# Attention with values of two key tiles in one block, and 21 instead of 19 key tiles' denominators added by GpSimd

### What is the reference?

```python
qkv = jnp.einsum('bchw,oc->bohw', x, w_qkv)
q, k, v = jnp.split(qkv, 3, axis=1)
q = to_heads(q) * SCALE            # (b, 4 heads, 4096, 32)
k = to_heads(k)
v = to_heads(v)
scores = jnp.einsum('bhnd,bhmd->bhnm', q, k)
attn = jax.nn.softmax(scores, axis=-1)
out = jnp.einsum('bhnm,bhmd->bhnd', attn, v)
out = out.transpose(0, 1, 3, 2).reshape(b, HEADS * DIM_HEAD, h, w)
return jnp.einsum('bchw,oc->bohw', out, w_proj) + b_proj[None, :, None, None]
```

### Which lines change?

TensorE multiplies the values of two key tiles after the scores of every even key tile, instead of those of one key tile after the scores of each. The set of key tiles whose denominators TensorE's ones take loses tiles 7 and 9 (11 remain), and GpSimd adds these two.

```diff
-PE_TILES = [kt for kt in range(NK) if kt >= 7 and kt % 2 == 1]
+PE_TILES = [kt for kt in range(NK) if kt >= 11 and kt % 2 == 1]
 POOL_TILES = [kt for kt in range(NK) if kt not in PE_TILES]
...
-                        if kt > 0:
-                            values(t, kt - 1)
-                        elif t > 0:
-                            values(t - 1, NK - 1)
+                        if kt % 2 == 0:
+                            for old in (t * NK + kt - 2, t * NK + kt - 1):
+                                if old >= 0:
+                                    values(old // NK, old % NK)
...
                 for t in range(NQ):
                     tile(t)
+                values(NQ - 1, NK - 2)
                 values(NQ - 1, NK - 1)
```

### What does the profiler show before the change?

One profiled execution on the slowest core, in us unless ns is written; L12 is line 12 of the kernel. 1 busy time (PEld: TensorE's weight loads), 2 busy tenths in 40 slices (PEclk: granted clock), 3 DMA queues, 4 the chain that ended last, 5 costly groups with the idle time before them and its releaser, 6 DMA issues.

```text
span 7080.5 us, 126151 instructions
## 1 busy us (share of the span) xinstructions
PE 6303.0 (89%) x33824; PEld 2824.2 (40%) x33824; DVE 4937.0 (70%) x11033; ACT 3706.4 (52%) x7594; POOL 3464.0 (49%) x2021
## 2 busy tenths in 40 slices
PE   6999988996699998899669999889966999988996
PEld 1222226663122222666312222266632222226663
DVE  6777727776677772777677777277767777727776
ACT  1777764441177776444117677644411777764441
POOL 0877763331087776333107777633310777763331
PEclk6999999997599999999759999999975999999997
DMA  1000000000100000000010000000001000000000
GB/s 51 4 6 3 4 4 0 0 0 0 49 4 6 4 3 4 0 0 0 3 46 4 6 4 3 4 0 0 0 8 41 4 6 4 3 4 0 0 0 12
DMA packets 30230, 52.02 MB, mean 7 GB/s; under 512 B 11112, under 2 KB 24304, under 8 KB 27760
## 3 DMA queue, kind: packets, MB, share of 16 engines
q1 hardware_dynamic: 29808, 46.81, 2.4%
HBM read 12.96 MB, written 8.39 MB: 3 GB/s over the span
## 4 chain that ended last, share of the span: by engine, by line
PE 75%; DVE 8%; ACT 7%; issue 6%; DMA 1%; DVEq 1%; SPq 1%; POOL 0%; ACTq 0%; POOLq 0%
PE PS L488 14%; PE PS L512 13%; PE PS L464 11%; PE PS L494 5%; PE PS L583 3%; PE PS L700 3%; PE PS L614 3%; PE PS L635 3%; PE PS L611 3%; PE PS L579 2%; PE PS L616 2%; DVE SM L1093 2%; PE PS L619 2%; PE PS L604 2%; ACT AR L812 2%
## 5 line engine op out<-in xcount | busy, mean ns | idle before, releaser
L776 ACT ACTIVATE AR<-PS,SM 128x512 f32<-128x512 f32 x4096 | 2495.8, 689 | 1259.7 <-PE PS L512 1255.1
L1093 DVE TENSOR_REDUCE SM<-PS 128x1 f32<-128x512 f32 x4096 | 2537.2, 682 | 762.9 <-PE PS L464 761.9
L936 POOL TENSOR_TENSOR AR<-AR 128x2048 f32<-128x2048 f32 x544 | 2463.3, 4528 | 626.0 <-ACT AR L776 608.6
L464 PE MATMUL PS<-KST,QST 96*128 96x512 f16 x3072 | 1310.9, 429 | 123.9 <-DMA QST<-QS 74.9
L512 PE MATMUL PS<-QST,KST 98*128 98x512 f16 x3072 | 1145.7, 388 | 48.4 <-ACT AR L776 48.4
L488 PE MATMUL PS<-AR,XT 128*32 128x512 f32 x8192 | 1111.0, 615 | 14.2 <-ACT SM L763 12.8
L512 PEld LDWEIGHTS PS<-QST,KST 98*128 98x128 f16 x3072 | 289.5, 98 | 1037.6 <-ACT AR L776 823.2
L807 ACT ACTIVATE AR<-PS 128x262 f32<-128x262 f32 x256 | 99.8, 390 | 952.5 <-PE PS L583 952.4
L464 PEld LDWEIGHTS PS<-KST,QST 96*128 96x128 f16 x3072 | 306.1, 100 | 673.2 <-DVE SM L1093 366.3
L964 POOL TENSOR_TENSOR AR<-AR,QS 128x256 f32<-128x256 f32 x256 | 225.1, 879 | 569.9 <-DVE AR L1210 569.9
L932 POOL TENSOR_TENSOR AR<-AR 128x2048 f32<-128x2048 f32 x32 | 145.1, 4534 | 698.7 <-ACT AR L776 698.7
(11 more groups left out here) (192 smaller groups left out, 8603.7 us busy)
## 6 DMA issues: line engine op xcount, KB each, us to landing
KST<-AR SPq DMA_DIRECT2D x48, 256.0 KB, 5.4
QST<-QS SPq DMA_DIRECT2D x288, 32.0 KB, 1.8
X<-x SPq DMA_DIRECT2D x16, 512.0 KB, 5.9
out<-X SPq DMA_DIRECT2D x4, 2048.0 KB, 8.5
SM<-QS SPq DMA_DIRECT2D x96, 32.0 KB, 1.9
QST<-convw_bc SPq DMA_DIRECT2D x8, 256.0 KB, 3.4
QST<-MR SPq DMA_DIRECT2D x48, 4.0 KB, 1.7
K<-consts SPq DMA_DIRECT2D x1, 576.0 KB
```

The source lines that it names most:

```text
L464: mm(PS[:, c % NM, :], QST[t % 3][0:QROWS, h, 128 * qs:128 * qs + 128], KST[0:QROWS, h, kg * 512:kg * 512 + 512], start=True, stop=True).t ...
L776: A(PR[:, (t * NK + kt) % SLOTS, h, :], PS[:, SCORES + (t * UNITS + u) % NS, :], ACT.Exp, scale=SC[:, 2:3]).then_inc(probs_ready, 1)
L936: g_.tensor_tensor(acc, acc, PR[:, (t * NK + kt) % SLOTS, :, :], ALU.add).then_inc(pool_added, 1)
L1093: v.tensor_reduce(MX[t % 2][:, h * 4 + qs, kg:kg + 1], PS[:, PLACE["max", t, n] % NM, :], AX.X, ALU.max).then_inc(wide_done, 1)
```

### How fast was the old version?

| | before |
|---|---|
| time, median of 3 runs (lowest to highest) | 7070.28 us (7068.39 to 7073.8) |
| profiled execution: time / span | 7082.29 us / 7080.5 us |
| TensorE matmuls busy | 6303.0 us (89%) |
| VectorE busy | 4937.0 us (70%) |
| ScalarE busy | 3706.4 us (52%) |
| GpSimd busy | 3464.0 us (49%) |

### What was expected?

TensorE sets the pace in attention. Full query tiles 118 us, last ones 48 and GpSimd 30 to 40 make about 7070 + 200; part may overlap, so 7245 us, range 7120 to 7320.

### Faster or slower?

The kernel now needs 2.2% more time.

The changed kernel takes 7224.52 us (median of 4 runs, 7223.67 to 7231.85), against 7070.15 us: a ratio of 1.0221, 95% interval 1.0208 to 1.0234. It is slower by 154 us.

What follows compares the result with a forecast made beforehand.

Steps and rivals of the forecast that it cites:

- main step: In attention's paired key tiles, a run of eight scores on three banks waits for ScalarE and VectorE: 6.05 us against 5.68.
- The size of the wait: In a pair's run of scores, the eighth waits for the fifth exponential: 3.7 us instead of 3.1.
- The saving by fewer switches: In attention's joined values, a second set adds 0.86 us instead of 0.99 and one switch goes: about 0.23 us a pair.
- A full query tile: On each of 28 query tiles, sixteen pairs cost 5.9 us, less 1.72: plus 4.2 us, 118 us in all.
- The last query tile: Each batch's last query tile, paced by exponentials: pair about 6.7 us, was 5.83; plus 12 us, 48 us over four batches.
- GpSimd: Ten additions in a row take 46 us, slot wanted after about 44: one or two us a query tile, 30 to 40 in all.
- The ones: Two key tiles of TensorE's ones removed per query tile, at 0.86 us each: 1.72 us saved.
- overlap: Part of the added time, about 200 us in sum, may overlap, so 7245 us was forecast.

### Why was the prediction right in its main step, and where it was off?

*The main cause.* The kernel became slower because the values of two key tiles in one block make TensorE run eight scores, and eight row-maximum products, with three PSUM banks for each. With the pairing alone the kernel took 7262.0 us, 193 us more than before; with only two key tiles' ones (the products that sum the denominators) moved to GpSimd it took 7032.3 us, 37 us less. The first bank must be read by ScalarE before the fourth score may use it, and so on: the last three of eight come at ScalarE's pace, 0.58 us each, instead of TensorE's 0.44 us. In the block of values that follows, ScalarE and VectorE empty their banks and stand idle (ScalarE 1.2 us, or 2.1 us with ones). The prediction named this mechanism, and it is shown: with exponentials and maxima cut to half their columns and TensorE's work unchanged, a pair of key tiles fell from 5.96 to 5.45 us, and the paired kernel became 28 us faster than the unpaired one with the same cut. How much of the wait is VectorE's was not separated from ScalarE's; in the last query tiles, which have no row maxima, ScalarE alone sets the same 0.58 us.

*The size of the wait.* The prediction had 0.6 us of wait for each pair, 0.23 us of saving, 0.37 us net; the terms that it lists for a pair add up to 6.08 us, not to its 6.05, which would have been 0.40 net. Measured were 0.51 us of wait, 0.24 us of saving and 0.27 us net (5.96 against 5.68 us, 6.82 against 6.55). The wait was sized with 0.61 us an exponential and 0.2 us for the hand-over, for the eighth score 3.7 us after the first; in a burst of eight ScalarE needs 0.59 us each, and the eighth score starts 3.48 us after the first (548.91 to 552.39), which leaves about 0.1 for the hand-over.

*The saving by fewer switches.* It was forecast at 0.23 us a pair and is 0.24 us where nothing waits (6.55 us unpaired, 6.31 us paired, with short exponentials). The Trainium skill, TensorEngine Tiling (Array Packing), section Key Properties, says that "Changing tiling mode (not just tile) drains the TensorE"; the values use 32 columns of weights and the scores 128, and here the step from the last product to the values is 0.31 us against 0.22 between products, and a set of values takes 0.99 us up to the next score where one more set of products like it adds 0.86, which agrees. That a drain is the cause isn't shown: the products also change from fp16 to fp32 there.

*A full query tile* (one between the first and the last of a batch). Forecast were +4.2 us, and from one copy of the values to the next it went from 109.9 us (four tiles, 497.29 to 937.05) to 114.1 (two, 397.77 to 625.97); the means over all 24 are the same. The agreement is partly luck: 16 pairs at 0.27 us less 1.7 us of ones are only +2.6. Most of the rest lies where VectorE turns to the previous query tile. Its reciprocal of the denominators (3.36 us) holds up the row maxima, and TensorE stands still behind them for 3.87 us, where it was 2.91 before. Then the granted clock is at the lower of its two levels (0.50, which is 1.2 instead of 2.4 GHz), as it was at this place before. But now two sets of values fall into it, which take 3.64 us instead of 1.92; before it was one set, 1.94 us instead of 1.06. TensorE's timeline of the changed kernel:

```profile
523.45 0.61 PE L464 MATMUL PS<-KST,QST 96*128 96x512 f16 x1 [3.87 <-DVE SM L1094]
...
525.69 3.64 PE L488 MATMUL PS<-AR,XT 128*32 128x512 f32 x16
```

And of the kernel before:

```profile
509.32 0.61 PE L464 MATMUL PS<-KST,QST 96*128 96x512 f16 x1 [2.91 <-DVE SM L1093]
...
511.56 1.94 PE L488 MATMUL PS<-AR,XT 128*32 128x512 f32 x8
```

The pair in which this happens, key tiles 3 and 4, became 1.35 us longer (10.6 to 11.9 us from first exponential to first exponential, means over the 24 query tiles), where a pair elsewhere loses 0.27. The prediction had not counted this.

*The last query tile* of a batch, which has no row maxima. The prediction had +12 us, from a pair of 6.7 us instead of 5.83. The pair with ones is 6.52 us, and the two pairs that lost their ones take 5.66, worth about +8 us over the tile (12 pairs at 0.69 less two at 0.17). The tile still grew by 14.5 to 15.8 us (90.9 to between 105.4 and 106.7 us). The difference is TensorE's clock, which the prediction left out, and in one batch also 1.5 us of wait for GpSimd: the granted clock was 1.00 through this tile before, and 0.92 after in the first batch, and each burst that it falls in is 1.5 to 1.7 us longer (8.22 against 6.52 us), five bursts in the first batch. With the pairing alone the clock was at 0.94 there, with the ones alone at 0.98, so the fall goes mostly with the pairing; that TensorE's stop and go brings it about was not tested by itself. The Trainium skill, TensorE: Matmul & The Clock Gate, section "A second HAM failure mode: psum-queue depth-cycling", describes a kernel whose clock goes up and down because TensorE pauses often between groups of matmuls on PSUM banks; the rows here agree with that, as the clock goes to 0.76 in one burst and back to 1.00 in the next (1000.00 to 1008.40 and 1008.40 to 1015.00 us).

*GpSimd.* This term failed: one or two us in every query tile, 30 to 40 us in all. ScalarE waited 20.6 us for GpSimd in the whole kernel, nearly all of it in each batch's first query tile (4.8 us in the first batch). The estimate let GpSimd run against the steady pace and left out the stop behind the denominators, in which GpSimd gets ahead. In the third query tile it has added key tile 10 at 445.7 us (404.29 + 9 x 4.6), and ScalarE reaches the burst that needs its slot at 448.22 us.

*The ones.* Forecast were 1.72 us in each of 32 query tiles, 55 us. Moved alone, they brought 37 us, and little of that in attention, as the table below shows: the two pairs that lost their ones do fall from 6.62 and 6.55 to 5.76 and 5.69 us, but 60.0 us of waits for GpSimd in first and last query tiles take most of it back. Moved beside the pairing, they brought 37 us as well (7262.0 to 7224.5), and there it is all in attention (3655.3 to 3618.5): at the slower pace ScalarE waits only 20.6 us for GpSimd.

*Outside attention.* The prediction had no change there. The table splits the profiled executions at the first exponential and the last copy of the values of each batch (one batch before: 170.15 to 1027.94 us, 857.8 us), summed over four batches; the remainder is the span less that. "Pairing alone" keeps the ones as before, "ones alone" keeps the values as before.

| | span | attention | remainder |
|---|---|---|---|
| before | 7080.5 | 3433.2 | 3647.3 |
| changed | 7223.4 | 3618.5 | 3604.9 |
| pairing alone | 7259.4 | 3655.3 | 3604.1 |
| ones alone | 7030.2 | 3428.5 | 3601.7 |

Attention grew by 185 us, more than the 166 us forecast for the pairs and the ones, and the untouched stages gave 42 us back. The profiled execution of the kernel before was itself 12 us above the median, so the spans differ by 143 us and not by 154; how these 12 us are split between the two columns isn't known. The forecast's terms came to about 200 us, and it took some 25 us off for overlap without a row to show it. So the forecast of 7245 us came within 21 us of the measured time because terms missed on both sides: GpSimd's 30 to 40 us too many, clock and denominators too few, and the remainder not seen at all.

### What carries over to other kernels?

Count the banks before making a run of products longer. A producer at 0.44 us and consumers at 0.6 us keep step over four products with three banks, since the pause behind the run lets the consumers catch up; over eight they don't, and the longer pause is then idle time. Here grouping work to save switches cost 0.51 us of wait for 0.24 us saved, because the group was longer than the buffers between the engines reach. When two changes go in together, run each alone: here one gained 37 us and the other lost 193. And split the times by stage before adding them up: in attention the two were 5 us of gain and 222 us of loss, and their sum there is not what both together cost.

### What did the runs show of the hardware that was not expected?

The same code ran at another clock behind different code. The stage behind attention (layer norm and what follows) is untouched, but from 18 to 50 us after the last copy of the values TensorE had a granted clock of 0.75 in the kernel before, 0.92 in the changed kernel and 0.98 with the ones alone. In the other three batches it was 0.75 to 0.76, 0.94 to 0.99, and 0.88 to 0.98. The stretches view of the three kernels, in this order:

```profile
1045.94:1077.94 32.00, 27.35 (x101) 16.27 (x99) 23.49 (x11) 11.03 (x19) 0.00 (x0) 0.75 0.00 1
```

```profile
1093.11:1125.11 32.00, 23.08 (x104) 13.78 (x105) 27.72 (x14) 12.03 (x19) 0.00 (x0) 0.92 0.00 1
```

```profile
1048.50:1080.50 32.00, 23.35 (x115) 14.42 (x113) 28.09 (x14) 12.98 (x21) 0.00 (x0) 0.98 0.00 1
```

About the same number of matmuls or more took 4 us less of TensorE's busy time. From the last copy of the values to the next batch's first exponential the kernel before needs 910 to 912 us, the other three (changed, pairing alone, ones alone) 897 to 902 us, and behind the last batch's copy 745 us against 736 to 737; that is the 42 to 46 us by which the remainder of the table falls. The whole of that stretch behind the first batch, before and in the changed kernel:

```profile
1027.94:1938.28 910.34, 751.37 (x3595) 467.63 (x3588) 647.80 (x1831) 299.52 (x867) 209.88 (x357) 0.83 0.03 10
```

```profile
1075.11:1974.96 899.85, 740.05 (x3595) 460.02 (x3588) 648.68 (x1831) 299.52 (x867) 207.57 (x357) 0.85 0.04 10
```

The instructions are the same in number, VectorE and ScalarE are busy for as long, and TensorE's busy time falls by 11.3 us where the stretch falls by 10.5. So the difference lies in TensorE's clock; why it is granted otherwise stays open, and up to 12 us of the 42 to 46 may belong to the one profiled execution of the kernel before. A gain of half a per cent from one edit, such as the 37 us of the ones alone, can therefore lie mostly outside of what was edited (attention itself gained 5 us in the profiled executions).
